# Factors and scales for pairs of tiles, rhs maxima folded in SBUF, and a new fill order in a recurrent mixer with an int8 gate

### What is the reference?

```python
# x (8, 2048, 512); all weights (512, 512)
xn = (x - mean) / sqrt(var + 1e-5)                       # by row
d = exp(-exp(time_decay))
prev[t] = state before t, state[t] = xn[t] + state[t-1] * d
v_in = xn * mix_v + prev * (1 - mix_v)
r_in = xn * mix_r + prev * (1 - mix_r)
s = sigmoid(r_in @ Wr.T) * (v_in @ Wv.T @ Wo.T)
lhs_scale = max(absmax_row(xn), 1e-12) / 127
rhs_scale = max(absmax_column(rhs), 1e-12) / 127
acc = int8(round(xn / lhs_scale)) @ int8(round(rhs / rhs_scale))
out = x + s * silu(acc * lhs_scale * rhs_scale)
```

### What was edited?

Five things change. The loads: Wo goes behind x3 instead of x7, and x6 and x7 behind Wr. The row factors on POOL are made for pairs of tiles (four small operations each time, twice as often on half the columns), and the row sums are taken 11 tiles ahead instead of 13. The row maxima are taken 6 tiles ahead instead of 8; the tiny bound 1e-12 is now a 513th column of `xn` that the maximum reads, ACT divides by 127, and DVE makes the inverse, all for pairs. The column maxima of rhs are folded over its four row blocks in SBUF into one tile, so that one tile instead of four is turned on PE and reduced on DVE. And the fill has a new order on every engine, while in ACT's slot `normalise` stands ahead of the upper halves.

```diff
 # SP, fill: loads
-                for t in range(2, 8):
+                for t in range(2, 4):
                     load_x(t)
                 load_weight(wo_in, Wo, wo_loaded)
+                for t in range(4, 6):
+                    load_x(t)
                 load_weight(wv_in, Wv, wv_loaded)
                 load_weight(wr_in, Wr, wr_loaded)
+                for t in range(6, 8):
+                    load_x(t)
                 load_weight(rhs_in, rhs, rhs_loaded)
 # PE, fill
+            def turn_maxima():
+                pe.wait_ge(rhs_folded, 1)
+                for c in range(HC):
+                    last = pe.transpose(R_ps[:, c * P:(c + 1) * P], rinv[:, c * P:(c + 1) * P], ident[:, :])
+                last.then_inc(rhs_turned, 1)
...
                 multiply_wvo(0)
                 pe.wait_ge(wr_ready, 1)
                 turn(wr_in, 2, wr_banks, wr_turned)
+                pe.wait_ge(bounds_ready, 1)
+                multiply_wvo(1)
+                pe.wait_ge(wr_ready, 3)
+                turn_maxima()
                 pe.wait_ge(wr_ready, 2)
                 turn(wr_in, 3, wr_banks, wr_turned)
                 turn_chunk(*of(3, 6))
-                pe.wait_ge(rhs_loaded, 16)
-                pe.wait_ge(wr_ready, 3)
-                turn(rhs_in, 0, rhs_banks, rhs_turned)
-                pe.wait_ge(wr_ready, 4)
-                turn(rhs_in, 1, rhs_banks, rhs_turned)
-                pe.wait_ge(colmax_done, 1)
-                turn(rhs_in, 2, rhs_banks, rhs_turned)
-                pe.wait_ge(colmax_done, 2)
-                turn(rhs_in, 3, rhs_banks, rhs_turned)
-                pe.wait_ge(bounds_ready, 1)
-                multiply_wvo(1)
                 pe.wait_ge(colscale_ready, 1)
-                spread(F_ps, colscale)
-                spread(R_ps, colinv).then_inc(scales_spread, 1)
+                spread(R_ps, colinv).then_inc(inverse_spread, 1)
                 pe.wait_ge(wvo_ready, 1)
                 multiply_wvo(2)
-                turn_chunk(*of(4, 6))
                 pe.wait_ge(wvo_ready, 2)
                 multiply_wvo(3)
+                pe.wait_ge(colscale_ready, 1)
+                pe.wait_ge(wr_ready, 4)
+                spread(F_ps, colscale).then_inc(scale_spread, 1)
+                turn_chunk(*of(4, 6))
 # ACT, slot
+                if live(u, 9):
+                    normalise(u, r)
                 if live(u, 5):
                     upper_r(u, r)
                     upper_v(u, r)
-                if live(u, 9):
-                    normalise(u, r)
+                if live(u, 6):
+                    row_scales(u, r)
                 if live(u, 4):
                     scale_rows(u, r)
+            def row_scales(u, r):      # ACT
+                ja, ga, gs = (r + 6) % GT, ((r + 6) // GT) % 2, ((r + 6) // GT) % GS
+                if ja % 2 == 1:
+                    wait(act, amax_done, u + 7)
+                    act.activation(lscale[:, gs, ja - 1:ja + 1], amax[:, ga, ja - 1:ja + 1], ACT.Copy,
+                                   scale=1.0 / INT8_MAX).then_inc(lscale_done, 1)
 # DVE
-            def column_maximum(c):
-                dve.wait_ge(rhs_turned, c + 1)
-                dve.tensor_reduce(colmax[:, c:c + 1], rhs_banks[c][:, :], AX_X, ALU.max,
+            def fold_maxima():
+                dve.wait_ge(rhs_loaded, 16)
+                dve.tensor_reduce(rinv[:, :], rhs_in[:, :, :].rearrange("p c n -> p n c"), AX_X, ALU.max,
+                                  apply_absolute_value=True).then_inc(rhs_folded, 1)
+
+            def column_scales():
+                dve.wait_ge(rhs_turned, 1)
+                dve.tensor_reduce(colmax[:, :], R_ps[:, :].rearrange("p (c n) -> p c n", n=P), AX_X, ALU.max,
                                   apply_absolute_value=True).then_inc(colmax_done, 1)
...
+            def row_inverses(u, r):
+                ja, gs = (r + 6) % GT, ((r + 6) // GT) % GS
+                if ja % 2 == 1:
+                    wait(dve, lscale_done, pairs(u, r, 6) + 1)
+                    dve.reciprocal(linv[:, gs, ja - 1:ja + 1], lscale[:, gs, ja - 1:ja + 1]).then_inc(linv_done, 1)
 # POOL
             def row_factors(u, r):
-                g = ((r + 13) // GT) % 2
-                n = groups(u, r, 13)
-                wait(pool, stats_done, u + 14)
+                g, j = ((r + 11) // GT) % 2, (r + 11) % GT
+                pair = slice(j - 1, j + 1)
+                n = pairs(u, r, 11)
+                wait(pool, stats_done, u + 12)
...
-                if live(u, 13) and (r + 13) % GT == GT - 1:
+                if live(u, 11) and (r + 11) % 2 == 1:
                     row_factors(u, r)
```

The last part of the fill on DVE, which is reordered as a whole:

```diff
+                lower_wvo(0)
+                column_scales()
+                row_maximum(*of(4, 6))
+                scan(*of(2, 5))
+                row_sums(*of(8, 11))
+                mix_r_in(*of(2, 5))
+                mix_v_in(*of(2, 5))
+                lower_wvo(1)
                 lower_wr(3)
...
                 scan(*of(3, 5))
-                row_moments(*of(10, 13))
-                lower_wvo(1)
+                lower_wvo(2)
                 mix_r_in(*of(3, 5))
                 mix_v_in(*of(3, 5))
-                row_sums(*of(11, 13))
-                row_maximum(*of(5, 8))
-                row_moments(*of(11, 13))
-                lower_wvo(2)
-                row_maximum(*of(6, 8))
                 dve.wait_ge(rhs_scaled, HC)
                 dve.tensor_scalar(wq[:, :, :], rhs_in[:, :, :], MAGIC, MAGIC, ALU.add, ALU.subtract).then_inc(wq_ready, 1)
+                row_sums(*of(9, 11))
+                row_moments(*of(8, 11))
+                row_moments(*of(9, 11))
                 lower_wvo(3)
```

More of the change, by code:

```diff
@@ L68, in mixer_kernel @@
         x_sb = sb("x_sb", [P, RING, H])
-        xn = sb("xn", [P, 2 * GT, H])
+        xn = sb("xn", [P, 2 * GT, H + 1])
         y = sb("y", [P, 2, H], I16)
@@ L155, in mixer_kernel @@
         wo_turned, wr_turned, rhs_turned, wvo_done = (sem(n) for n in ("wo_turned", "wr_turned", "rhs_turned", "wvo_done"))
+        rhs_folded = sem("rhs_folded")
         woT_ready, prep_step = sem("woT_ready"), sem("prep_step")
@@ L159, in mixer_kernel @@
         colmax_done, colscale_ready = sem("colmax_done"), sem("colscale_ready")
-        scales_spread, rscale_ready, rinv_ready, rhs_scaled = (
-            sem(n) for n in ("scales_spread", "rscale_ready", "rinv_ready", "rhs_scaled"))
+        scale_spread, inverse_spread, rscale_ready, rinv_ready, rhs_scaled = (
+            sem(n) for n in ("scale_spread", "inverse_spread", "rscale_ready", "rinv_ready", "rhs_scaled"))
         sums_ready, maxima_ready, bounds_spread, bounds_ready = (
@@ L326, in fill @@
                 turn(wr_in, 0, wr_banks, wr_turned)
-                pe.wait_ge(woT_ready, HC)
-                turn(wr_in, 1, wr_banks, wr_turned)
+                pe.wait_ge(mix_copied, 1)
+                turn(wo_in, 3, wo_banks, wo_turned)
                 turn_chunk(*of(2, 6))
+                pe.wait_ge(woT_ready, 1)
                 pe.wait_ge(sums_ready, 2)
@@ L332, in fill @@
                 spread(Y_ps, wmax).then_inc(bounds_spread, 1)
+                pe.wait_ge(woT_ready, HC)
+                turn(wr_in, 1, wr_banks, wr_turned)
                 pe.wait_ge(wv_loaded, 16)
+                pe.wait_ge(woT_ready, HC)
                 multiply_wvo(0)
@@ L471, in normalise @@
                 j, g, ring = (r + 9) % GT, ((r + 9) // GT) % 2, (r + 9) % RING
-                wait(act, rstd_done, groups(u, r, 9) + 1)
-                act.activation(xn[:, g * GT + j, :], x_sb[:, ring, :], ACT.Identity, bias=nmr[:, g, j:j + 1],
+                wait(act, rstd_done, pairs(u, r, 9) + 1)
+                act.activation(xn[:, g * GT + j, 0:H], x_sb[:, ring, :], ACT.Identity, bias=nmr[:, g, j:j + 1],
                                scale=rstd[:, g, j:j + 1]).then_inc(xn_done, 1)
@@ L477, in scale_rows @@
                 j, g = (r + 4) % GT, ((r + 4) // GT) % GS
-                wait(act, linv_done, groups(u, r, 4) + 1)
+                wait(act, linv_done, pairs(u, r, 4) + 1)
                 wait(act, yT_done[r % 2], pairs(u, r, 2) * 16 + 16)
-                act.activation(y[:, r % 2, :], xn[:, (g % 2) * GT + j, :], ACT.Copy, scale=linv[:, g, j:j + 1]).then_inc(y_done, 1)
+                act.activation(y[:, r % 2, :], xn[:, (g % 2) * GT + j, 0:H], ACT.Copy, scale=linv[:, g, j:j + 1]).then_inc(y_done, 1)
+            def row_scales(u, r):
[4 more added lines that the diff above has]
+                                   scale=1.0 / INT8_MAX).then_inc(lscale_done, 1)
             def sigmoid_f(u, r):
@@ L512, in fill @@
                 tables()
[L513 to L516, removed]
+                normalise(*of(0, 9))
+                normalise(*of(1, 9))
+                normalise(*of(2, 9))
+                normalise(*of(3, 9))
+                row_scales(*of(1, 6))
                 act.wait_ge(mix_ready, 1)
                 mix_x_r(*of(0, 5))
+                mix_x_v(*of(0, 5))
```

(139 more changed lines are left out.)

20 lines of the change are left out of this document (2 added, 18 removed).

### What did one profiled run look like?

The page is one execution under the profiler, slowest core; times in us unless marked ns, Lnnn a source line. Parts: engine busy times, 40 slices in busy tenths (PEclk is TensorE's granted clock), DMA queues, the critical chain, the costliest instruction groups (busy, mean ns, idle before and its releaser), DMA issues.

```text
span 876.5 us, 14255 instructions
## 1 busy us (share of the span) xinstructions
PE 851.3 (97%) x4137; PEld 425.9 (49%) x4201; DVE 813.8 (93%) x1256; ACT 716.3 (82%) x1175; POOL 684.1 (78%) x652
## 2 busy tenths in 40 slices
PE   3899999999999999999999999999999999999998
PEld 2444454544544545445444454454544544545444
DVE  6999999999999999999999999999999999998863
ACT  6878888888888888888888888888888888888862
POOL 1578888778878778788777887877878877788785
PEclk9999999999999999999999999999999999999999
DMA  8213333333333333333333333333333333331222
GB/s 320 71 37 120 103 96 103 102 104 93 102 108 102 96 102 102 96 113 94 104 102 96 105 99 108 102 96 102 102 96 110 94 106 102 96 102 55 73 60 61
DMA packets 108799, 88.38 MB, mean 101 GB/s; under 512 B 73820, under 2 KB 74088, under 8 KB 108776
## 3 DMA queue, kind: packets, MB, share of 16 engines
q1 hardware_dynamic: 108776, 88.12, 34.6%
HBM read 37.75 MB, written 33.55 MB: 81 GB/s over the span
## 4 chain that ended last, share of the span: by engine, by line
PE 93%; issue 0%; DVE 0%; ACT 0%; DVEq 0%
PE VO_ps L366 13%; PE R_ps L368 13%; PE VO_ps L368 13%; PE R_ps L367 13%; PE VO_ps L367 13%; PE R_ps L366 13%; PE F_ps L380 12%; PE XT L304 6%; DVE x_sb L704 0%; DVE gate L701 0%; PE XT L380 0%; DVE gate L695 0%; ACT gate L489 0%; DVEq L694 0%; DVE bn L658 0%
## 5 line engine op out<-in xcount | busy, mean ns | idle before, releaser
L854 POOL TENSOR_TENSOR gate<-gate 128x512 f32<-128x512 f32 x127 | 161.3, 1270 | 132.9 <-ACT gate L485 132.7
L366 PE MATMUL VO_ps<-wvo_hi,v_hi 128*128 128x512 f16 x512 | 193.6, 378 | 0.7 <-DVE wvo_lo L605 0.7
L366 PE MATMUL R_ps<-wr_hi,r_hi 128*128 128x512 f16 x512 | 194.0, 379 | 0.0
L367 PE MATMUL R_ps<-wr_lo,r_hi 128*128 128x512 f16 x512 | 194.0, 379 | 0.0
L368 PE MATMUL R_ps<-wr_hi,r_lo 128*128 128x512 f16 x512 | 194.0, 379 | 0.0
L367 PE MATMUL VO_ps<-wvo_lo,v_hi 128*128 128x512 f16 x512 | 193.6, 378 | 0.0
L368 PE MATMUL VO_ps<-wvo_hi,v_lo 128*128 128x512 f16 x512 | 193.6, 378 | 0.0
L628 DVE TENSOR_TENSOR_SCAN state<-decay,state,XT 128x512 f32<-128x512 f32 x128 | 162.9, 1273 | 22.4 <-ACT W L452 19.9
L858 POOL TENSOR_TENSOR gate<-gate 128x512 f32<-128x512 f32 x127 | 162.0, 1276 | 18.2
L828 POOL TENSOR_TENSOR r_lo<-r,r_hi 128x512 f16<-128x512 f32 x128 | 148.8, 1162 | 19.6 <-ACT r_hi L457 19.6
L863 POOL TENSOR_TENSOR x_sb<-x_sb,gate 128x512 f32<-128x512 f32 x127 | 161.9, 1275 | 0.3
(11 more groups left out here) (122 smaller groups left out, 1199.4 us busy)
## 6 DMA issues: line engine op xcount, KB each, us to landing
x_sb<-in_L_attn_x_dram SPq DMA_DIRECT2D x128, 256.0 KB, 2.6
out_dram<-x_sb SPq DMA_DIRECT2D x127, 256.0 KB, 2.3
yT<-y SPq DMA_TRANSPOSE x128, 2.5
gate<-in_L_attn_Wo_dram SPq DMA_DIRECT2D x1, 1024.0 KB, 8.0
wv_in<-in_L_attn_Wv_dram SPq DMA_DIRECT2D x1, 1024.0 KB, 10.2
gate<-in_L_attn_Wr_dram SPq DMA_DIRECT2D x1, 1024.0 KB, 12.4
rhs_in<-in_L_ffn_rhs_dram SPq DMA_DIRECT2D x1, 1024.0 KB, 14.0
out_dram<-x_sb SPq DMA_DIRECT2D x2, 128.0 KB, 1.9
```

The source lines that it names most:

```text
L366: pe.matmul(bank[:, out], hi[:, g, c, cols], w_hi[:, c, out], start=(c == 0), stop=False)
L367: pe.matmul(bank[:, out], hi[:, g, c, cols], w_lo[:, c, out], start=False, stop=False)
L854: pool.tensor_tensor(sf[:, r % 2, :], sf[:, r % 2, :], f1[:, r % 2, :], ALU.mult).then_inc(silu_done, 1)
```

### How long did it take before?

| what | value |
|---|---|
| time, median of 3 | 877.61 us |
| the profiled execution's own time, its span | 878.28 us, 876.5 us |
| PE busy | 851.3 us (97%) |
| DVE busy | 813.8 us (93%) |
| ACT busy | 716.3 us (82%) |
| POOL busy | 684.1 us (78%) |
| chain that ended last | PE 93% |
| normalise (ACT L473) | 128 x 816 ns |
| wait of DVE in the scan (L628) | 22.4 us in 128 |
| granted TensorE clock | full in all 40 slices |

### What happened to the run time?

Change in run time: -0.31%.

The changed kernel takes 875.14 us (median of 8 runs, 874.04 to 876.22) against 877.88 us (8 runs, 877.40 to 878.28): a ratio of 0.9969, 95% interval 0.9958 to 0.9980, or 2.7 us less. The profiled execution took 874.67 us, with a span of 872.9 us against 876.5 us.

The account below looks back on a forecast made before the run. TensorE was taken to bound the slots, so only their gapless start could move: 1.4 us from loads plus 2.7 us of DVE work made 4.1 us, less 0.4 us for new waits, 3.7 us; forecast 873.9 us, range 872.2 to 876.0 us.

Parts of the forecast that it names:

- Nothing lengthens a slot: Slots: TensorE bounds them, busy 597.58 of 600 us; no matmul leaves a slot, so each should keep its length.
- The scales need Wr, so 1.4 us is what the loads give: Fill: Wr lands 1.4 us earlier, Wo 2.8 us; the weight scales need Wr, so their chain gains 1.4 us.
- The loads alone: Fill: the earlier landing of Wr counted as a separate term of 1.4 us off the first product with v.
- DVE loses two row sums and two row maxima, 2.7 us, and the fold costs about what the four maxima cost: DVE between weight scales and first product with v: 0.69 and 0.67 us each saved, 2.7 us; fold roughly replaces four maxima.
- 0.4 us for new waits: Fill: an allowance taken back from the 4.1 us of gains, leaving 3.7 us.
- PE's waits for DVE shrink, and it loses three turns, 2.0 us: PE in the fill: three rhs turns fewer, 2.0 us; waits shrink behind a Wv-Wo product, so PE should hardly limit the gain.
- The rival: a longer slot: Slots: normalise delays DVE's lower v, pair factors load POOL; 0.05 us per slot, 6.4 us lost, 880.3 us; slower: 0.06.

### Why the forecast held, and which of its steps did not

The forecast was 873.9 us (872.2 to 876.0), and 875.14 us was measured, against 877.88 us before. The main cause of the measured 2.7 us is that the slots begin earlier. In the profiled executions the first matmul that needs the product of Wv and Wo (the first product with v) starts at 44.59 us instead of 48.12 us, and all behind it is 828.3 us long, before the change 828.4 us. Between the fill's start and that matmul lies the spread of the weight maxima, the short PE operation behind which DVE makes the scales of the weights. So the gain of 3.53 us is the sum of three stretches: Wo is on PE 2.62 us earlier (10.89 against 13.51 us), from there to the spread it takes 0.46 us longer, and from the spread to the first product with v 1.37 us less (24.78 against 26.15 us). With the loads of before put back in the changed kernel it took 876.74 us: the order of the loads is worth 1.6 us in the medians, the rest of the change 1.2 us. The profiled executions are further apart than the medians, 3.6 us in their own times (878.28 and 874.67 us). The measured time lies in the range, but the sum of the forecast was too large, 3.7 us against 2.7 us: it had 1.4 us for the loads and 2.3 us for the rest.

**"Nothing lengthens a slot."** The forecast was that the change touches only the time ahead of the slots. Held: PE is busy 597.53 of 600 us between 200 and 800 us, before 597.58.

**"The scales need Wr, so 1.4 us is what the loads give."** The forecast took the landing of Wr as the start of the chain. The size was near (1.6 us in the medians), the step was wrong. ACT measures and copies Wo before it measures Wr. Before the change it came to Wr at 19.87 us, 0.95 us behind its arrival on PE at 18.92 us; after, at 17.58 us, with Wr on PE at 17.61 us. So it is the chain of Wo that ended last before, and the spread came 2.16 us earlier in the profiled execution, not 1.4 us. That gain moves with the landing of Wo: in the profiled executions of six kernels with the new order of loads PE took up Wo at 9.9 to 12.4 us, in two with the old order at 13.2 and 13.5 us. In the changed kernel Wo came at 10.89 us and the spread at 19.81 us; with two row sums and two row maxima added in the fill, they came at 12.36 and 21.21 us. A still earlier Wo brought nothing there: with the row factors held back in the fill Wo was on PE at 9.91 us and the spread at 19.85 us, as PE then waited 0.91 us for normalised rows. In the changed kernel itself Wr and the turns behind it on PE had become the last to end: PE waited 2.49 us for Wr and then worked without a gap from 17.61 us to the spread. That this also makes the single times of the changed kernel spread over 2.2 us, against 0.9 us before, fits but isn't shown, as each kernel has the trace of one execution only.

**The loads alone.** The forecast treated them as a term of their own. They are not: in the kernel before they made it 6.6 us slower (884.53 us), since the row sums of tiles 6 and 7 stood in DVE's queue ahead of the maximum of Wv and the first scan, and x6 and x7 now land behind Wr. With these two sums moved behind the first scan it was 877.88 us, as before the change. So the loads are worth 1.6 us only with the rest of the change around them.

**"DVE loses two row sums and two row maxima, 2.7 us, and the fold costs about what the four maxima cost."** The two halves of this term came out differently. The row work was near: four such operations put back in the changed kernel took 2.4 us of DVE, as the recorded widths of 0.7 us overlap and each starts 0.6 us behind the last, and made the stretch from the spread to the first product with v 1.8 us longer, since the last of them meet slack of 0.6 us. The fold was mis-sized: with the reduction behind it, it keeps DVE for 4.34 us, against 2.46 us for the four maxima, 1.9 us more, where the forecast had nothing. Yet DVE's part, from its reduction behind the spread to the last lower half, shrank by 2.40 us (from 25.41 to 23.01 us), close to the 2.3 us that the forecast had with its 0.4 us for new waits taken off. That is luck, as two gains that it didn't have made up for the fold. DVE had three waits in that part before the change, 0.86 us in sum, and has none after. And rounding rhs into integers took 2.2 us in all three traces without the new fill order and 1.2 us in all five with it, 0.9 us less: before the change it started at 45.24 us beside a running POOL operation, and after it at 41.25 us, ahead of one.

Of these 2.40 us only 1.37 us reached the first product with v. DVE's reduction starts 1.10 us behind the start of the spread instead of 0.69 us, and the last lower half ends 0.67 us ahead of the product, which it had held up before. From 37.59 us on PE's own work sets the time, 7.0 us without a gap.

**"PE's waits for DVE shrink, and it loses three turns, 2.0 us."** Its waits between the spread and the first product with v stayed at 3.0 us (2.97 before, 2.99 after), moved from the end to the fold; its own work there fell by 1.4 us. So in sum they did not shrink, and PE, whose own work ends last, held back 0.6 us of what DVE gained.

**Undoing the fold.** The excess of the fold can't be had back by undoing it alone: with four turns and four maxima instead, the kernel took 875.99 us (873.99 to 877.19). The fold runs on DVE while PE makes two products of 3.6 us each, and in the one arrangement of the turns that was run they have to wait for these. So the fold is dear on DVE and cheap in time, given this order.

**The rival: a longer slot.** The forecast named as its strongest rival that `normalise`, put ahead of the upper halves on ACT, delays DVE's lower half of v in each slot. Its mechanism was there and its price was nil. The waits of DVE between 200 and 800 us, first before the change, then after:
```profile
DVE state L628 <- ACT W L452: 10.1, 27, 1.0
```
```profile
DVE v_lo L675 <- ACT v_hi L470: 25.8, 88, 0.3
DVE state L653 <- ACT W L459: 1.1, 5, 0.2
```
With normalise ahead of the upper halves DVE waits up to 0.3 us for the upper half of v in 88 slots. DVE is also busy 24 us less in that stretch, and PE never waited for it.

**The pairs.** The row factors are now made on POOL for two tiles at a time instead of four. With the factors of the first eight tiles held back to the timing of groups of four, the changed kernel took 875.05 us: the pairs bring nothing in the fill as it is now ordered.

### What carries over to other kernels?

In this kernel an earlier load helped only when no engine's queue met, ahead of the work that it feeds, something that waits for the load pushed back. So change loads and queue orders together, and look for the engine that waits for a tile it doesn't need yet. Where all stages behind a certain instruction have a fixed length, take the start of that instruction in each trace as the measure: it resolves tenths of a microsecond where the times of single runs differ by two. Then add up the busy time and the waits of each engine up to it, and compare with the forecast term by term, as terms can cancel. Ask which weight's chain really ends last before you price a landing: the engine that consumes it may still be busy with the one before.

### What did the runs show of the hardware?

A DVE operation of four columns took as long as the POOL operation beside it. The lines are from the timelines of POOL and DVE before the change:
```profile
207.28 1.27 POOL L863 TENSOR_TENSOR x_sb<-x_sb,gate 128x512 f32<-128x512 f32 x1
207.30 1.28 DVE L675 TENSOR_SCALAR lscale<-amax 128x4 f32<-128x4 f32 x1
```
It ends with POOL's at 208.6 us; alone, in the fill, it took 0.14 us. Over its 32 executions it has a median of 1.27 us. The change moves it to ACT, where it takes 0.21 us for two columns. It had taken 28.1 us of DVE between 200 and 800 us, and DVE is busy 24 us less there after the change, with 3 us more for the inverses. The same meeting the other way round, in the changed kernel:
```profile
41.25 1.22 DVE L820 TENSOR_SCALAR wq<-rhs_in 128x2048 bf16<-128x2048 f32 x1
```
```profile
41.40 2.08 POOL L843 TENSOR_TENSOR r_lo<-r,r_hi 128x512 f16<-128x512 f32 x1 [0.62 <-ACT r_hi L464]
```
Here DVE was first, and POOL's operation took 2.08 us instead of 1.16 us; before the change the rounding of rhs met a running POOL operation and took 2.16 us instead of 1.22 us. The Trainium skill, SBUF — State Buffer, Who interferes with whom, says that DVE in a mode that uses two ports, which a `tensor_scalar` can enter, contends with GpSimd (POOL): whoever of the two issues first holds the shared pair of ports for its whole instruction, and the other blocks. Both traces agree with that: before the change the rounding ended 1.1 us behind POOL's operation, and after it POOL's operation 1.0 us behind the rounding.

The fold reads four elements that lie a row of 2 KB apart for each result, and took 3.70 us for 2048 elements, 1.8 ns for each, against 2.26 us or 1.1 ns for the maximum over neighbours. The Trainium skill, SBUF — State Buffer, Door 1: The DMA port swizzle, tells of lines of 16 bytes and of a penalty for each access that goes to a new one; the trace agrees with its direction, and no run here took the stride alone.

The granted clock of TensorE fell to 1.2 GHz (0.50) from about 18 to 21.5 us in the profiled execution of the changed kernel, after PE had waited 2.49 us for Wr, where before the change it kept 2.4 GHz (1.00) throughout the fill. It cost little: the spread took 1.06 us instead of 0.62 us in the execution with the pairs held back, which kept its clock; the two started at 19.81 and 19.85 us, and DVE's reduction came 1.10 us behind the one and 0.83 us behind the other. With the loads of before in the changed kernel the clock stood at 0.50 from 21 to 27.8 us and a product of Wv and Wo took 5.63 us instead of 3.60 us; that took up waits of PE, which fell from 2.99 to 0.77 us, and from the spread to the first product with v it was 24.40 us, no longer than the 24.78 us of the changed kernel. A width of 1.06 us doesn't need the lower clock, though: the first turns of Wo took 1.06 to 1.11 us before the change, behind a wait of PE of 8.03 us, at a granted 1.00, and why isn't shown.
